# One block for attention and experts; other tiles, banks and queues around the hand-over and the drain

**Profiler page.** One profiled execution on the slowest core, in us unless ns is written; L12 is line 12 of the kernel. 1 busy time (PEld: TensorE's weight loads), 2 busy tenths in 40 slices (PEclk: granted clock), 3 DMA queues, 4 the chain that ended last, 5 costly groups with the idle time before them and its releaser, 6 DMA issues. The chain is left out here.

```text
span 2134.1 us, 38526 instructions
## 1 busy us (share of the span) xinstructions
PE 1836.6 (86%) x13626; PEld 1301.4 (61%) x13626; DVE 1230.3 (58%) x2500; ACT 958.5 (45%) x3070; POOL 148.0 (7%) x196
## 2 busy tenths in 40 slices
PE   6999999999999999999999999867767667666673
PEld 5788888888878888888888888722111111111132
DVE  6788788788878888888878878621000000000043
ACT  4667666666666666666666666620000000000000
POOL 0010011010010010011001101100000000000000
PEclk9999999999999999999999999979888888888865
DMA  7566566656555666556656665869999999999999
GB/s 218 121 167 152 131 162 160 152 141 160 148 152 143 159 156 154 142 146 164 157 132 158 160 150 131 247 260 421 431 426 424 428 429 424 428 432 426 424 353 380
DMA packets 106440, 519.93 MB, mean 244 GB/s; under 512 B 22989, under 2 KB 23117, under 8 KB 82190
## 3 DMA queue, kind: packets, MB, share of 16 engines
q1 hardware_dynamic: 85718, 460.68, 66.1%
q0 software_dynamic: 11856, 40.38, 5.5%
q10 hardware_dynamic: 8704, 16.78, 2.1%
HBM read 344.99 MB, written 38.40 MB: 180 GB/s over the span
## 5 line engine op out<-in xcount | busy, mean ns | idle before, releaser
L394 ACT ACTIVATE pr<-S,negmax 128x256 f32<-128x256 f32 x1024 | 476.8, 472 | 443.1 <-DVE negmax L597 438.0
L597 DVE TENSOR_REDUCE negmax<-S 128x2 f32<-128x512 f32 x512 | 351.5, 687 | 184.1 <-PE S L757 181.0
L767 PE MATMUL TP<-ident,pr 128*128 128x128 f32 x2048 | 307.3, 272 | 1.0 <-ACT pr L394 0.7
L1056 PE MATMUL OP<-ring,hT 128*32 128x512 f32 x1024 | 172.4, 834 | 100.9 <-DMA ring<-L_ffn_w_in 98.5
L767 PEld LDWEIGHTS TP<-ident,pr 128*128 128x128 f32 x2048 | 235.9, 140 | 2.0 <-issue 1.0
L718 PE MATMUL A<-cT,w_k 128*128 128x256 f32 x1536 | 216.1, 291 | 4.3 <-DVE cT L542 3.0
L718 PE MATMUL A<-xT,w_q 128*128 128x256 f32 x1536 | 216.5, 291 | 3.8 <-DVE w_q L678 3.8
L757 PE MATMUL S<-k_stack,q_stack 128*128 128x256 f32 x1024 | 209.8, 287 | 7.7 <-issue 3.3
L727 PE MATMUL A<-w_o,oT 128*128 128x512 f32 x768 | 209.4, 408 | 0.7 <-DVE oT L588 0.6
L727 PE MATMUL A<-w_v,cT 128*128 128x512 f32 x768 | 208.4, 407 | 0.0
L394 ACT ACTIVATION_READ_ACCUMULATOR pr<-S,negmax 128x1 f32 x1024 | 203.8, 199 | 0.0
(11 more groups left out here) (123 smaller groups left out, 2194.2 us busy)
## 6 DMA issues: line engine op xcount, KB each, us to landing
ring<-L_ffn_w_in SPq DMA_DIRECT2D x136, 1024.0 KB, 27.4
ring<-L_ffn_w_in SPq DMA_DIRECT2D x30, 4096.0 KB, 34.6
q_stack<-qk SPq DMA_DIRECT2D x512, 128.0 KB, 2.3
k_stack<-qk SPq DMA_DIRECT2D x512, 128.0 KB, 2.4
xt<-x_in SPq DMA_DIRECT2D x32, 512.0 KB, 3.5
ct<-ctx_in SPq DMA_DIRECT2D x32, 512.0 KB, 3.8
x<-x_in POOLq DMA_DIRECT2D x32, 512.0 KB, 4.9
x_scratch<-x POOLq DMA_DIRECT2D x32, 512.0 KB, 3.3
```

What stands on the lines that cost most here:

```text
L394: last = nc.scalar.activation(pr[:, s % 2, q, :], S[s % 2][:, T * q:T * q + T], ACT.Exp, bias=negmax[:, s % 2, q:q + 1], accum_out=den[:, ...
L597: nc.vector.reduce_max(negmax[:, s % 2, :], S[s % 2][:, :].rearrange("p (q t) -> p q t", q=TT), axis=AX.X, negate=True).then_inc(maxed, 1)
L767: last = turn(TP[hh % 2][:, T * kt + P * qt:T * kt + P * qt + P], pr[:, hh % 2, qt, P * kt:P * kt + P], ident[:])
L1056: last = mm(OP[n][B * c:B * c + B, :], hT[:, n, s, B * c:B * c + B], ring[:, PER * n + KC + c, D * s:D * s + D], start=(s == 0), stop=(s = ...
```

**Old kernel.**

| | before |
|---|---|
| median of 3 runs | 2138.28 us (2136.61 to 2139.55) |
| profiled execution, its own time | 2135.9 us |
| its span in the trace | 2134.1 us |
| mean granted TensorE clock | 0.932 |
| attention stage | 0 to about 1400 us |
| its tail, and the hand-over between blocks | about 1400 to 1430 us |
| experts | about 1430 to 2047 us |
| combine and stores | about 2047 to 2134 us |
| share of busy time | PE 86%, VectorE 58%, ScalarE 45%, GpSimd 7% |
| bytes by DMA | 519.93 MB |

**Computes.**

```python
B, S, D, E, H, K = (64, 1024, 512, 32, 2048, 8)   # x is (32, 256, 512): b=32, s=256

def ffn_ref(x, gate_w, gate_b, w1, w2):
    b, s, d = x.shape
    logits = jnp.einsum('bsd,ed->bse', x, gate_w) + gate_b
    probs = jax.nn.softmax(logits, axis=-2)               # over the tokens
    vals_t, idx_t = jax.lax.top_k(probs.transpose(0, 2, 1), K)
    ...
    tok = jnp.take_along_axis(x, flat_idx[:, :, None], axis=1).reshape(b, K, E, d)
    merged = jnp.einsum('bked,bke->bed', tok, vals)
    h = jnp.einsum('bei,eih->beh', jnp.concatenate([merged, ones], -1), w1)
    h = jax.nn.gelu(h, approximate=False)
    o = jnp.einsum('bej,ejo->beo', jnp.concatenate([h, ones], -1), w2)
    out_tok = jnp.einsum('beo,bke->bkeo', o, vals).reshape(b, K * E, d)
    return jnp.zeros_like(x).at[jnp.arange(b)[:, None], flat_idx].add(out_tok)

x = x + tanh(g_xattn[0]) * mha(layernorm(x), ctx, ctx, Wq, bq, ...)   # 16 heads of 32
x = x + tanh(g_ffn[0]) * ffn_ref(layernorm(x), gate_w, gate_b, w1, w2)
```

**Change tried.** Both parts now run in one block; the tiles of the experts are laid over tiles of the attention, and they use the same eight PSUM banks, so explicit waits stand where the end of a block stood. The last batch's LN2 writes to a free tile (over `pr`) and not in place, and no longer waits for the store of x2; its second half is turned in another bank (`TP[1]`) and copied by VectorE. `picked` is loaded in two parts, seven groups with the biases and the last one right after the routing. `outs` is loaded half by SyncE's queue and half by ScalarE's, the latter after the rows of expert 30. The output tensor's layout in DRAM is [batch, partition, 2, 512], and the host turns it back. The diff leaves out the new indentation.

```diff
-class Joint:
-    def __init__(self, nc, st, sh):
-        self.outs = st.enter_context(nc.sbuf_tensor("outs", [P, NG, D], F32))
-        self.xr = sh.over("xr", 0, [P, B, TT, D])
-        self.pk = st.enter_context(nc.sbuf_tensor("pk", [P, NG, T], F32))
-        self.p_in = sem("p_in_f")
+        self.pk = self.over("pk", SLOTS * HID + NG * KC * P + 3 * TT * D, [P, NG, T])   # in Shared
+        self.p_in = sem("p_in")
+class Place:
+    def tile(self, name, at, shape):
+        return self.nc.alloc_sbuf_tensor_at(name, shape, F32, offset=at)
...
+        x2_end = pr[:].rearrange("p a c t -> p (a c t)").rearrange("p (t n) -> p t n", t=TT)
... SyncE, end of the attention
             sp.wait_ge(pv, 4 * B)
             sh.load_biases(sp, w1, w2)
+            sp.wait_ge(p_out, 16 * (NG - 1))
+            sp.dma_start(sh.pk[:, 0:NG - 1, :], picked_dram[:, 0:NG - 1, :]).then_inc(sh.p_in, 16)
             sp.wait_ge(x2_out, 16 * B)
             sp.wait_ge(o_mm, 2 * B)
             pieces_to(6, 7, 12)
             sp.wait_ge(p_out, 16 * NG)
             pieces_to(13)
+            sp.dma_start(sh.pk[:, NG - 1, :], picked_dram[:, NG - 1, :]).then_inc(sh.p_in, 16)
... ScalarE
-                copy(x2T[(k - 1) % GB][:, 2 * i:2 * i + 2, :]..., M[:, :]).then_inc(x2T_out, 1)
+                if b < B or i == 0:
+                    copy(x2T[(k - 1) % GB][:, 2 * i:2 * i + 2, :]..., M[:, :]).then_inc(x2T_out, 1)
... VectorE
             if s == 12 and fin:
-                after(dve, x2_out, 16 * b)
-                norm_apply(b - 1, x2[:, q, :, :], ln2, n2_step, n2_out)
+                if b < B:
+                    after(dve, x2_out, 16 * b)
+                    norm_apply(b - 1, x2[:, q, :, :], ln2, n2_step, n2_out)
+                else:
+                    after(dve, turned, H * B)
+                    norm_apply(b - 1, x2[:, q, :, :], ln2, n2_step, n2_out, x2_end)
+            if s == 14 and b == B:
+                after(dve, x2T_mm, 2 * B)
+                after(dve, m_out, 16 * (NG - 1))
+                nc.vector.tensor_copy(x2T[GB - 1][:, 2:4, :]..., TP[1][:, :]).then_inc(x2T_out, 1)
... TensorE
             if s == 14 and fin:
-                after(pe, x2T_out, 2 * (b - 1) + 1)
-                turn_tiles(x2[:, q, :, :], 1, x2T_mm)
+                if b < B:
+                    after(pe, x2T_out, 2 * (b - 1) + 1)
+                    turn_tiles(x2[:, q, :, :], 1, x2T_mm)
+                else:
+                    after(pe, pT_act, 8 * B)
+                    after(pe, pT_dve, 8 * B)
+                    turn_tiles(x2_end, 1, x2T_mm, TP[1])
... experts_and_combine
-        block = st.enter_context(nc.Block())
+    block = place.block
+    h = place.tile("h", place.early, [P, 2, D])        # hT, part, o the same; outs at place.late;
+    HP, TPh, OP, FP = (place.banks[2 * i:2 * i + 2] for i in range(4))
+    def load_outs(eng, k):
+        eng.dma_start(outs[E * k:E * k + E - 2, :, :], outs_dram[0:E - 2, NG * k:NG * k + NG, :]).then_inc(outs_in, 16)
... SyncE
+        sp.wait_ge(place.x2_done, NG)
         for i in range(EARLY, SLOTS):
             sh.load_piece(sp, w1, w2, 1, 1, i - PER)
         with sp.Fori(1, NP) as i:
             ...
-            sp.dma_start(pk[:], picked_dram).then_inc(jt.p_in, 16)
             for n in range(2):
                 sp.wait_ge(stored[n], 16 * (NP - 1))
-            for k in range(GB):
-                sp.dma_start(outs[E * k:E * k + E - 2, :, :], outs_dram[0:E - 2, NG * k:NG * k + NG, :])...
+            load_outs(sp, 0)
+            load_outs(sp, 1)
... ScalarE
-            with act.Fori(1, NP) as i:
+            with act.Fori(1, NP - 1) as i:
                 expert(i * 2, 0, i)
                 expert(i * 2 + 1, 1, i)
+            expert(E - 2, 0, NP - 1)
+            for n in range(2):
+                act.wait_ge(stored[n], 16 * (NP - 1))
+            load_outs(act, 2)
+            load_outs(act, 3)
+            expert(E - 1, 1, NP - 1)
             for b in range(B):
                 act.wait_ge(y_sum, slot_of(b, TT - 1) + 1)
-                act.dma_start(out[b].rearrange("(t p) n -> p t n", p=P), xr[:, b, :, :]).then_inc(x_out, 16)
+                act.dma_start(out[b], xr[:, b, :, :]).then_inc(x_out, 16)
... VectorE, TensorE
         dve.wait_ge(sh.m_in, 32)
+        dve.wait_ge(place.merged_done, NG)
...
         pe.wait_ge(bias_in, 32)
+        pe.wait_ge(place.const, 5 + HC)
...
-        pe.wait_ge(jt.p_in, 16)
+        pe.wait_ge(sh.p_in, 32)
... kernel
-    out = nc.dram_tensor("y_out", [B, T, D], F32, kind="ExternalOutput").ap()
+    out = nc.dram_tensor("y_out", [B, P, TT, D], F32, kind="ExternalOutput").ap()
+    return y.reshape(B, P, TT, D).transpose(0, 2, 1, 3).reshape(B, T, D)
```

More of the change, by code:

```diff
@@ L674, in low_weights @@
-            def low_weights(n):
-                for k in (0, KH):
-                    dve.wait_ge(split_hi, 2 * n + 1 + k // KH)
-                    nc.vector.scalar_tensor_tensor(weights[n][:, 1, k:k + KH, :], raw[n][:, k:k + KH, :],
-                                                   SCALE if n == 0 else 1.0, weights[n][:, 0, k:k + KH, :], ALU.mult,
-                                                   ALU.subtract).then_inc(split_lo, 1)
-            dve.wait_ge(x_in, 16)
-            for t in range(TT):
-                norm_sums(0, t, xt, ln1, n1_sum, n1_mom)
@@ L685, in _ @@
-            norm_step(0, ln1, n1_guess, n1_step)
-            norm_apply(0, xt, ln1, n1_step, n1_out)
-            both_halves(0, 0, xT, xT_mm, xT_hi, xT_lo)
-            both_halves(0, 1, xT, xT_mm, xT_hi, xT_lo)
-            for n in range(3):
-                low_weights(n)
-            dve.wait_ge(tanh_out, 2)
-            step(-1, -1, 3)
-            low_weights(3)
-            dve.wait_ge(pack_in, 16)
-            for kk in range(KC):
-                last = nc.vector.tensor_copy(bv_wide[:, kk, :], bv_col[:, kk:kk + 1].broadcast_to([P, P]))
@@ new lines, in step @@
+                    else:
+                        after(dve, turned, H * B)
+                        norm_apply(b - 1, x2[:, q, :, :], ln2, n2_step, n2_out, x2_end)
+                if s in (0, 1) and ahead:
+                    after(dve, x_in, 16 * (b + 3))
+                    norm_sums(b + 2, s, xt, ln1, n1_sum, n1_mom)
+                if s == 4 and ahead:
+                    norm_step(b + 2, ln1, n1_guess, n1_step)
+                if s == 7 and ahead:
+                    norm_apply(b + 2, xt, ln1, n1_step, n1_out)
@@ new lines, in step @@
+                if s == 14 and b == B:
+                    after(dve, x2T_mm, 2 * B)
+                    after(dve, m_out, 16 * (NG - 1))
+                    nc.vector.tensor_copy(x2T[GB - 1][:, 2:4, :].rearrange("p a t -> p (a t)"),
+                                          TP[1][:, :]).then_inc(x2T_out, 1)
+                if s == 0 and has(b, GB + 1, B + 2) and k == 1:
+                    after(dve, lg_out, g)
+                    nc.vector.reduce_max(rt[:, 0:1], lg[:], axis=AX.X, negate=True).then_inc(r_max, 1)
@@ new lines, in step @@
+                if s == 1 and has(b, GB + 1, B + 2) and k == 1:
+                    done = N_RDVE * (g - 1)
+                    after(dve, r_exp, g)
+                    nc.vector.reciprocal(rt[:, 2:3], rt[:, 1:2]).then_inc(r_dve, 1)
+                    after(dve, r_dve, done + 1)
+                    nc.vector.tensor_scalar(lg[:], lg[:], rt[:, 2:3], None, ALU.mult).then_inc(r_dve, 1)
+                    after_apart(dve, r_dve, done + 2, passed)
+                    nc.vector.max(top8[:], lg[:]).then_inc(r_dve, 1)
+                    after(dve, p_out, 16 * (g - 1))
+                    after(dve, r_t, g - 1)
+                    after_apart(dve, r_dve, done + 3, passed)
+                    nc.vector.match_replace(picked[:], top8[:], lg[:], 0.0).then_inc(r_dve, 1)
+                    after(dve, r_dve, done + 4)
+                    nc.vector.tensor_tensor(picked[:], lg[:], picked[:], ALU.subtract).then_inc(r_dve, 1)
@@ new lines, in low_weights @@
+        def low_weights(n):
+            for k in (0, KH):
+                dve.wait_ge(split_hi, 2 * n + 1 + k // KH)
+                nc.vector.scalar_tensor_tensor(weights[n][:, 1, k:k + KH, :], raw[n][:, k:k + KH, :],
+                                               SCALE if n == 0 else 1.0, weights[n][:, 0, k:k + KH, :], ALU.mult,
+                                               ALU.subtract).then_inc(split_lo, 1)
+        dve.wait_ge(x_in, 16)
+        for t in range(TT):
+            norm_sums(0, t, xt, ln1, n1_sum, n1_mom)
@@ new lines, in _ @@
+        norm_step(0, ln1, n1_guess, n1_step)
+        norm_apply(0, xt, ln1, n1_step, n1_out)
+        both_halves(0, 0, xT, xT_mm, xT_hi, xT_lo)
+        both_halves(0, 1, xT, xT_mm, xT_hi, xT_lo)
+        for n in range(3):
+            low_weights(n)
+        dve.wait_ge(tanh_out, 2)
+        step(-1, -1, 3)
+        low_weights(3)
+        dve.wait_ge(pack_in, 16)
+        for kk in range(KC):
```

(204 more changed lines are left out.)

1385 lines of the change are left out of this document (607 added, 778 removed).

**Forecast.** The DMA engines were taken to set the pace from first expert to last store, weights streaming at 424 GB/s without a gap. Savings of 5.9 + 2.5 + 1.5 + 2.4 = 12.3 us gave 2126 us, range 2119 to 2133.

**After the run.** About level: a run takes 0.35% less time than it did.

| | before | changed |
|---|---|---|
| first runs, median | 2138.28 us | |
| median of 20 runs each, side by side | 2139.16 us (2136.61 to 2145.39) | 2133.16 us (2126.80 to 2139.37; one run of 2636 us at a much lower clock stays out of this range and of the ratio) |
| ratio, changed to before | | 0.9965, 95% interval 0.9958 to 0.9973 |
| profiled execution, span | 2135.9 us, 2134.1 us | 2134.71 us, 2132.9 us |

By the ratio the change saves 0.35%, or 7.5 us (5.8 to 9.0) of 2139; the two medians differ by 6.0 us. The two profiled executions lie only 1.2 us apart: that of before is 3.3 us under its median, that of after 1.6 us over. So the two spans must not be compared; their stages may be.

The account below looks back on a forecast made before the run.

Parts of the forecast that it names:

- Hand-over: Between attention and first expert matmul: LN2's wait 1.8 us, second turning 1.0, last copy to matmul 3.1; together 5.9 saved.
- Picked weights out of the drain: After the last weights' load: 1.05 MB of picked weights leave a saturated stretch, saving 2.5 us at 424 GB/s.
- Rows of 4 KB: Final stores, 16.78 MB at 382 GB/s: at the weights' rate 39.6 us, not 43.9; 2.4 of these 4.3 us saved.
- Half of the outs on a second queue: Near the end, 2036 to 2054 us: loads beside weights win back 1.5 of 7.6 us; delaying expert 31's weights only voids this.
- Attention: Start to about 1400 us: unchanged; strongest counter-case, new layout of tiles and code slows it 1% or 14 us, giving 2140 us.

**Why the prediction was right in direction and too large in size.**

The forecast was 12.3 us faster, 2126 us in a range of 2119 to 2133; measured were 7.5 us (5.8 to 9.0) by the ratio, which is 2131 us; the median, 2133.2 us, lies at the edge of the range. The bound was named rightly: the stretch from the first refill of the ring to the last weights' load takes 566.0 us before and after, so the weight stream is shifted and neither stretched nor shortened, and the hand-over's gain comes out at the end. The main cause of the measured gain is this: from the load of the biases to the first refill kernels with the old hand-over take 41.6 and 41.1 us in two profiles, kernels with the new one 35.0 to 37.0 in eight, 35.8 in the mean, 5.6 us less. The drain, from the last weights' load to the end, gave 2.5 to 3.3 us more (130.8 before, 128.3 and 127.5 in two profiles of the new drain). With the new hand-over and the old drain the kernel was 6.2 us faster (ratio 0.9971, interval 0.9957 to 0.9985).

Term by term:

- **Hand-over, forecast 5.9 us: right, 6.5 in the two profiles, 5.6 in the mean.** LN2 waits 0.11 us for its turn and not 1.78 (1.7 us, 1.8 forecast). From the first turning to the logits pass 2.16 us and not 3.71 (1.6 us, 1.0 forecast): the second turning no longer waits for a copy, and the clock helped, which the forecast did not have in it. Before, TensorE had idled 6.2 us, and each four turnings took 1.11 us at a granted clock of 0.50 (1.2 GHz). Now it had idled 4.5 us; the first four took 0.66 us at 1.00 (2.4 GHz), the second four 0.89 us at 0.60 in the mean, as the clock fell on the way. From the last copy to the first expert matmul pass 0.67 us and not 3.57 (2.9 us, 3.1 forecast). The remaining 0.4 us of the 6.5 are the first expert's matmuls, 5.34 us and not 5.78.
- **Picked weights out of the drain, forecast 2.5 us: right, by subtraction.** With the picked weights late and rows of 2 KB the drain takes 130.8 us, with both new 126.0 (outs on one queue in both); 1.7 us of these 4.7 are the rows, so 3.0 us are the picked weights. No run changed them alone.
- **Rows of 4 KB, forecast 2.4 us: right in kind, too large.** Putting back the rows of 2 KB lengthens the drain by 1.7 us, and on the kernel before the rows of 4 KB alone shorten it by 1.5 (129.3 and not 130.8). After the last addition the stores flow at 420 GB/s and not 395. In the last 5 us they are no faster: 125 and 120 GB/s with rows of 4 KB, 158 and 179 with rows of 2 KB. The guess of 2.4 out of 4.3 us took no account of that end.
- **Half of the outs on a second queue, forecast a gain of 1.5 us: wrong in sign, a loss of 2.3.** This is the step that failed. With all outs on one queue the drain takes 126.0 us, with half of them on ScalarE's 128.3, and 127.5 in a second profile of the same drain; the times (ratios 0.9961 and 0.9965) do not resolve the difference. The forecast said that ScalarE's loads beside the weights would hide part of a slow transfer, and at worst would only void the gain. But the slow loads hold the DMA engines: for 20 us only 242 GB/s flow, with the engines' busy share at 1.02, and now the weights of expert 31 stand in that stretch. Its second layer starts 41.1 us after the last weights' load and not 35.2, the combine 6.5 us later, and the slow transfer is not hidden but moved. Another dip, of 338 and 277 GB/s for 2 us each, some 55 us after the last weights' load, appears only with the loads on ScalarE's queue ahead of the weights. Reckoned against 424 GB/s, from 26 to 60 us after the last weights' load the kernel with two queues loses 10.1 us (265 GB/s for 24 us, 377 for 10) and that with one 8.9 (277 and 398); in the last 5 us it loses 3.6 (120 GB/s) and 2.6 (206). These 1.2 and 1.0 us are nearly all of the 2.3; why the last 5 us differ is open. The queue still held x2, so the DMA engines stayed busy while the combine waited; that fits a loss well below the 6.5 us by which it slipped.

The Trainium skill, "DMA: Bandwidth & Descriptors", section "Issuing engines are not separate DMA queues", says that DMAs of the scalar, sync and gpsimd engines run on the same 16 DMA engines and interleave. By that rule a second queue brings no rate, and the trace agrees: 242 GB/s in the slow stretch with two queues, 246 before with one.

- **Attention, forecast to stay as it is: not settled.** In the two profiles compared the biases load 7.9 us later, which would have hidden the whole gain of the hand-over. But two profiles of the old attention give 1395.7 and 1398.5 us, and eight of the new 1396.9 to 1403.6, 3.7 us later in the mean. Part is a meeting of engines: when GpSimd adds the last batch's residual bias just as VectorE applies LN2 of batch 30, two tensor_scalars take 2.8 to 2.95 us and not 0.99, and the last step (store of x2 of batch 30 to that of batch 31) 25.5 to 26.6 us; without the meeting 22.5 in all five profiles. It met in five of seven new kernels that left it open, in none of two old ones; held apart by a wait, the step took 22.5 us but the time fell by 0.9 us only, within the uncertainty. The gains of the stages, 5.6 and 2.9 us (127.9 us in the mean of two profiles of the changed drain against 130.8), sum to 8.5; measured are 7.5, and the difference is inside the interval, whose lower end, 5.8 us, leaves some 2.7 us for a slower attention. Whether the new placement costs that much or nothing stays open.

The Trainium skill, "SBUF — State Buffer", section "SBUF: two separate sides", says that VectorE and GpSimd share one pair of SBUF ports as an exclusive lock: of a GpSimd operation and a VectorE operation that uses the pair, the one that starts first has it for its whole instruction, and the other is blocked. The trace is in keeping with that: GpSimd's two additions start at 1391.34, 0.01 us ahead of VectorE's two instructions, and end at 1394.01; VectorE's end at 1394.30, after 2.95 us where 0.99 do alone.

So 12.3 forecast minus 3.8 for the second queue's sign (+1.5 to -2.3), minus 0.7 to 0.9 for the rows, plus 0.5 for the picked weights, minus 0.3 for the hand-over (5.6 in the mean), is about 7.9 us, beside 7.5 measured. That the sum comes so near is in part luck, since single stages scatter by 1 to 2 us.

**What to carry to other kernels.**

In a stretch where the DMA engines are busy throughout, bytes and rate counted here: taking 1 MB out of it paid some 3 us, doubling the row of the stores 1.5 to 1.7, while a second queue for a slow load paid nothing and delayed what shared the stretch, here the last weights. Measure the rate of each transfer in its own window before splitting it. And cut the trace at marks that both kernels have before comparing spans: the hand-over and the drain of this kernel agree within 1 to 2 us from profile to profile, while its first 1400 us scatter by almost as much as the whole change brings.

**What the runs showed of the hardware.**

- While the outs come, 1.97 MB in rows of 16 KB from a DRAM scratch, the DMA engines move only 200 to 240 GB/s in all, half of the 424 of the weights, with their busy share at 1.0. Four loads of 30 rows to 30 partitions (205 GB/s over 12 us), two queues side by side (212 at the same distance from the last weights' load), one load to 120 partitions (218), and 112 rows in one transfer (230) are all slow. Over the 24 us from 26 us after the last weights' load on, the mean is 280 GB/s before, 265 changed, 277 on one queue, 281 side by side, 281 in one load and 292 with 112 rows. The cause stays open. The Trainium skill, "SBUF — State Buffer", section "Can I just issue two DMAs to hit both halves?", says that two transfers to the two halves serialize, and that only one spanning all partitions reaches every port. The first agrees with the two pairs of loads run at the same time on two queues (212 GB/s, and 205 with all on one queue). One transfer over 120 partitions, not all 128, did not help here (218).
- Over 10 us after the last addition, with nothing beside them, stores of 2 KB rows flow at 392 to 398 GB/s, stores of 4 KB rows at 413 to 421.
- Two tensor_scalars of 128x512 that take 0.99 us alone take 2.8 to 2.95 us beside GpSimd's additions.
